# Reordering the expert stage of a mixture-of-experts kernel: gate and up ahead of the transposed product and down

**Profiler page.** How to read it: one execution, slowest core, us unless ns; L and a number is a source line. 1 busy time by engine, 2 the same in 40 slices (tenths; PEclk the granted TensorE clock), 3 DMA queues, 4 the chain that set the end, 5 groups by cost and what they waited for, 6 DMA issues and landing times.

```text
span 300.4 us, 5789 instructions
## 1 busy us (share of the span) xinstructions
PE 247.4 (82%) x1729; PEld 190.1 (63%) x1729; DVE 171.5 (57%) x522; ACT 134.1 (45%) x415; POOL 197.5 (66%) x263
## 2 busy tenths in 40 slices
PE   8678999999879688889999999999999967990000
PEld 4345655556456466678888888888888855870000
DVE  2788999999974266654455444544434432320195
ACT  2678898989851555533333333333333222220000
POOL 7565656666343777677878786877877878866200
PEclk9799999999999999999999999999999999897555
DMA  7999777974531487768777776777875555554699
GB/s 244 375 362 325 219 250 236 367 257 131 175 122 55 131 234 246 222 158 176 162 171 167 162 153 129 152 176 170 177 160 95 102 83 95 88 61 54 161 388 324
DMA packets 32542, 56.45 MB, mean 188 GB/s; under 512 B 3840, under 2 KB 19200, under 8 KB 32512
## 3 DMA queue, kind: packets, MB, share of 16 engines
q1 hardware_dynamic: 21952, 38.77, 39.6%
q0 software_dynamic: 10560, 17.31, 31.3%
HBM read 39.91 MB, written 16.15 MB: 187 GB/s over the span
## 4 chain that ended last, share of the span: by engine, by line
PE 37%; DVE 21%; issue 17%; DMA 11%; POOL 10%; ACT 2%; DVEq 0%; SPq 0%; POOLq 0%
PE ps L857 12%; PE ps L845 6%; DMA sum<-probs,index 5%; POOL sum L403 5%; DVE sbias L439 4%; DMA xe<-table,index 4%; POOL xe L392 4%; PE ps L823 4%; PE ps L838 3%; DVE tok_sb L608 3%; PE ps L831 2%; DVE slot_hot L511 2%; PE ps L702 2%; DVE tok_sb L482 2%; PE ps L715 2%
## 5 line engine op out<-in xcount | busy, mean ns | idle before, releaser
L403 POOL DMA_INDIRECT sum<-probs,index x52 | 81.7, 1572 | 22.4 <-issue 15.4
L392 POOL DMA_INDIRECT xe<-table,index x64 | 63.4, 991 | 23.7 <-issue 16.7
L857 PE MATMUL ps<-tok_sb,token_hot 128*128 128x256 bf16 x576 | 71.8, 275 | 0.0
L857 PEld LDWEIGHTS ps<-tok_sb,token_hot 128*128 128x128 bf16 x576 | 57.0, 99 | 9.2 <-issue 0.2
L845 PE MATMUL ps<-wgu_sb,xeT 128*128 128x192 f32 x256 | 53.2, 331 | 0.0
L674 ACT ACTIVATE probs<-ps 128x256 f32<-128x256 f32 x52 | 20.0, 384 | 73.9 <-PE ps L823 70.9
L571 DVE COPY hT<-ps 96x128 f32<-96x128 f32 x64 | 18.4, 287 | 47.5 <-PE ps L838 46.5
L593 DVE SCALAR_TENSOR_TENSOR h<-ps,xe,sg 128x96 f32<-128x96 f32 x64 | 20.2, 315 | 35.8 <-ACT sg L688 35.1
L845 PEld LDWEIGHTS ps<-wgu_sb,xeT 128*128 128x128 f32 x256 | 40.5, 192 | 0.1
L823 PE MATMUL ps<-wd_sb,hT 96*128 96x256 f32 x128 | 38.3, 380 | 0.5 <-DVE hT L571 0.5
L621 ACT ACTIVATE probs<-ps,sbias 128x256 f32<-128x256 f32 x64 | 29.5, 473 | 7.8 <-DVE sbias L439 7.8
(11 more groups left out here) (93 smaller groups left out, 349.4 us busy)
## 6 DMA issues: line engine op xcount, KB each, us to landing
wgu_sb<-in_wgu SPq DMA_DIRECT2D x32, 384.0 KB, 4.0
tok_sb<-in_tok SPq DMA_DIRECT2D x16, 384.0 KB, 5.7
wd_sb<-in_wd SPq DMA_DIRECT2D x32, 192.0 KB, 4.6
sum<-zeros SPq DMA_DIRECT2D x2, 2176.0 KB, 10.9
wgu_sb<-sum SPq DMA_DIRECT2D x16, 256.0 KB, 5.5
table<-row SPq DMA_DIRECT2D x16, 160.0 KB, 1.9
out_x<-tok_sb SPq DMA_DIRECT2D x8, 256.0 KB, 3.1
xe<-table,index POOLq DMA_INDIRECT x64, 3.1
```

The costliest lines, as they stand in the source:

```text
L392: pool.indirect_dma_start(xe[:, r, :], None, table, bass.IndirectOffsetOnAxis(ap=index[:, e:e + 1], axis=0)).then_inc(gathered[r], 16)
L403: pool.indirect_dma_start(sums[n], bass.IndirectOffsetOnAxis(ap=index[:, e:e + 1], axis=0), ye[:, k % YRING, :], None, compute_op=ALU.add) ...
L857: mm = pe.matmul(comb_ps(t % 2), token_hot[:, t % 2, k // PARTS, :], ye_parts[:, k // PARTS, k % PARTS, :], start=(k == 0), stop=(k == HOT ...
```

**Old kernel.**

| what | value |
|---|---|
| median of three runs | 304.84 us |
| profiled execution | 302.16 us |
| its span in the trace | 300.4 us |
| TensorE (PE) busy | 247.4 us, 82% |
| GpSimd (POOL) busy | 197.5 us, 66% |
| VectorE (DVE) busy | 171.5 us, 57% |
| ScalarE (ACT) busy | 134.1 us, 45% |
| chain that ended last | PE 37%, DVE 21%, issue 17%, DMA 11%, POOL 10% |

**Task.**

```python
x = x + xattn(layernorm(x), ctx, ctx)      # softmax over q^T k, 256 x 256 per sequence
n = layernorm(x)
probs = softmax(n @ router_weight)          # 64 experts
topw, topi = top_k(probs, 8); topw /= topw.sum(-1)
# every expert e gathers its tokens (xe), then
h  = silu(xe @ gate_proj[e]) * (xe @ up_proj[e])   # 256 -> 96
ye = h @ down_proj[e]                               # 96 -> 256
x = x + sum over a token's experts of weight * ye
```

**Patch.** TensorE's step had the order down, transpose of the gathered rows, transpose of h, gate and up. It gets the order transpose of the rows, gate and up, transpose of h, down. ScalarE's and VectorE's steps are ordered in the same way. ScalarE's copy of the middle part (`mid_ready`) moves one step later. Instructions, operands and buffers stay as they are.

```diff
@@ VectorE, step_e
+                if ok(1):
+                    e, a, r = s - 1, (s - 1) % 2, (s - 1) % XRING
+                    dve.wait_ge(sg_ready, e + 1)
...
+                                             ).then_inc(h_ready, 1)
+                if ok(4) and s - 4 < HOT:
...
                 if ok(3) and s - 3 < HOT:
...
-                if ok(1):
-                    dve.wait_ge(sg_ready, e + 1)
...
@@ ScalarE, step_e
+                if ok(0):
+                    act.activation(xeT[:, a, :], xeT_ps(a), ACT.Copy).then_inc(xeT_copied, 1)
+                if ok(1):
+                    act.activation(sg[:, a, :], gu_ps(a)[:, 0:INNER], ACT.Silu).then_inc(sg_ready, 1)
+                if ok(4) and s - 4 < HOT:
+                    e = s - 4
+                    act.wait_ge(rest_ready, e + 1)
+                    act.activation(ye_parts[:, e, 1, :], rest_ps, ACT.Copy).then_inc(mid_ready, 1)
                 if ok(3):
                     act.wait_ge(ye_ready, e + 1)
...
-                if ok(0):
-                if ok(3) and s - 3 < HOT:
-                if ok(1):
@@ TensorE, step_e
+                if ok(0):
+                        mm = pe.transpose(xeT_ps(a)[:, c * P:(c + 1) * P], xe[:, r, c * P:(c + 1) * P], ident[:, :])
+                if ok(1):
+                        mm = pe.matmul(gu_ps(a), xeT[:, a, c * P:(c + 1) * P],
...
+                if ok(2):
+                    pe.transpose(hT_ps, h[:, a, :], ident[:, :]).then_inc(hT_ready, 1)
                 if ok(3):
                     pe.matmul(ye_ps(e), hT[:, a, :], wd_sb[:, e % SLOTS, :], start=True, stop=True
                               ).then_inc(ye_ready, 1)
-                if ok(0):
-                if ok(2):
-                if ok(1):
```

More of the change, by code:

```diff
@@ L560, in step_e @@
                                              ).then_inc(comb_added, 1)
+                if ok(2):
+                    e, a = s - 2, (s - 2) % 2
+                    dve.wait_ge(hT_ready, e + 1)
+                    reused(dve, ye_ready, e, 2)
+                    dve.tensor_copy(hT[:, a, :], hT_ps).then_inc(hT_copied, 1)
+                if ok(1):
+                    e, a, r = s - 1, (s - 1) % 2, (s - 1) % XRING
+                    dve.wait_ge(sg_ready, e + 1)
+                    reused(dve, hT_ready, e, 2)
+                    dve.scalar_tensor_tensor(h[:, a, :], gu_ps(a)[:, INNER:2 * INNER],
+                                             xe[:, r, D + e:D + e + 1], sg[:, a, :], ALU.mult, ALU.mult
+                                             ).then_inc(h_ready, 1)
                 if ok(4) and s - 4 < HOT:
@@ L587, in step_e @@
                                       ).then_inc(token_hot_ready, 1)
-                if ok(1):
-                    e, a, r = s - 1, (s - 1) % 2, (s - 1) % XRING
-                    dve.wait_ge(sg_ready, e + 1)
[L592 to L595, removed]
             run(step_e)
@@ L664, in step_e @@
             def step_e(s, ok):
+                if ok(0):
+                    e, a = s, s % 2
+                    act.wait_ge(xeT_ready, e + 1)
+                    reused(act, gu_ready, e, 2)
+                    act.activation(xeT[:, a, :], xeT_ps(a), ACT.Copy).then_inc(xeT_copied, 1)
+                if ok(1):
+                    e, a = s - 1, (s - 1) % 2
+                    act.wait_ge(gu_ready, e + 1)
+                    reused(act, h_ready, e, 2)
+                    act.activation(sg[:, a, :], gu_ps(a)[:, 0:INNER], ACT.Silu).then_inc(sg_ready, 1)
[3 more added lines that the diff above has]
+                    act.activation(ye_parts[:, e, 1, :], rest_ps, ACT.Copy).then_inc(mid_ready, 1)
                 if ok(3):
@@ L674, in step_e @@
                         act.activation(ye[:, r, :], ye_ps(e), ACT.Copy).then_inc(ye_copied, 1)
-                if ok(0):
[L676 to L679, removed]
-                if ok(3) and s - 3 < HOT:
-                    e = s - 3
-                    act.wait_ge(rest_ready, e + 1)
-                    act.activation(ye_parts[:, e, 1, :], rest_ps, ACT.Copy).then_inc(mid_ready, 1)
-                if ok(1):
[L685 to L688, removed]
             run(step_e)
@@ L814, in step_e @@
                     pe.wait_ge(late_loaded[(s - 1 - EARLY) // LATE], 32)
+                if ok(0):
+                    e, a, r = s, s % 2, s % XRING
+                    pe.wait_ge(gathered[r], 16 * (e // XRING + 1))
+                    reused(pe, xeT_copied, e, 2)
+                    for c in range(DC):
+                        mm = pe.transpose(xeT_ps(a)[:, c * P:(c + 1) * P], xe[:, r, c * P:(c + 1) * P], ident[:, :])
+                    mm.then_inc(xeT_ready, 1)
+                if ok(1):
+                    e, a = s - 1, (s - 1) % 2
+                    pe.wait_ge(xeT_copied, e + 1)
+                    reused(pe, h_ready, e, 2)
+                    for c in range(DC):
+                        mm = pe.matmul(gu_ps(a), xeT[:, a, c * P:(c + 1) * P],
+                                       wgu_sb[:, e % SLOTS, c * 2 * INNER:(c + 1) * 2 * INNER],
+                                       start=(c == 0), stop=(c == DC - 1))
+                    mm.then_inc(gu_ready, 1)
+                if ok(2):
+                    e, a = s - 2, (s - 2) % 2
+                    pe.wait_ge(h_ready, e + 1)
+                    reused(pe, hT_copied, e, 1)
+                    pe.transpose(hT_ps, h[:, a, :], ident[:, :]).then_inc(hT_ready, 1)
                 if ok(3):
```

**Predicted.** TensorE was taken to bound the early expert steps, GpSimd's gathers and scatters the rest. Only the first scatter's wait counted: 304.84 - 1.0 = 303.8 us, stated as 303.6 us, range 301.0 to 306.5.

**Outcome.** The edit cost 1.0% of the run time.

The changed kernel's median is 307.44 us (305.73 to 311.41, 8 runs) beside 306.34 us for the kernel before (302.71 to 309.87, 8 runs). The ratio is 1.0102, 95% interval 1.0058 to 1.0146: about 1% slower by this ratio, while the medians differ by 1.1 us, 0.4%. The ratio leaves out runs more than 1.5% above a kernel's fastest, which keeps the four lowest of eight of the kernel before (302.71 to 304.97 us) and seven of eight of the changed kernel (305.73 to 309.1 us).

A forecast was written before the change was run, and what follows sets the result against it.

The forecast's parts named there:

- TensorE's wait for h: Early expert steps: 14 transposes waited 5.8 us in all for VectorE's h; most should go, about 0.3 us each step.
- The first scatter comes 1.0 us sooner: First scatter of the expert stage: its 1.34 us wait on ScalarE's down copy shrinks to 0.30 us, saving 1.0 us.
- From there on GpSimd sets the pace, and TensorE's lead turns into waits: After the first scatter: gather and scatter every 3.19 us, TensorE's step about 2.7 us; its lead becomes waits for gathers.
- 304.84 - 1.0 = 303.8 us, with a range up to 306.5: Whole kernel: 304.84 us less the first scatter's 1.0 us; 303.6 us said, range 301.0 to 306.5, chance 0.89 within 2%.
- A lowered clock is the way to a slower end: Expert stage: a dozen lowered-clock steps cost 15 us, slack hides 8.5, giving about 311 us; chance of slower 0.05.

**Why the prediction was wrong.**

The prediction was that TensorE's wait for h goes, that the first scatter then starts 1.0 us sooner, and that the kernel takes 304.84 - 1.0 = 303.8 us; it said 303.6 us, giving no reason for the last 0.2 us, with a range of 301.0 to 306.5 us. Measured were 307.44 us, beside 306.34 us for the kernel before.

The main cause of the measured 1% is not the new order, as far as the runs can tell. It is TensorE's clock in the last router step, ahead of every instruction that the change moves. From the start of the attention's last eight matmuls (L715, from `probs` and `vT`) to the first gather it took 12.5 us in the four traces where that clock fell to 1.2 GHz at about 85 to 86 us, and 9.3 us in the seven where it stayed at 2.4 GHz: 3.2 us on the chain that sets the end. On one chip all eleven runs of the kernel before were of a low mean clock (0.912 to 0.927), with a median of 308.69 us. With TensorE's small gaps in two router steps filled by spare matmuls the clock stayed full there in every trace, and the kernel before took 304.99 us, the changed kernel with the same filling 303.47 us.

All eight runs of the changed kernel in the result had a mean clock of 0.916 to 0.929. For the kernel before it is known only for the profiled run, 0.946; that its eight runs were a mixture is inferred from their two-group spread and from later runs, not seen. Nor does a trace show the kernel before, unfilled, with this fall: its three unfilled traces have the full clock, and the four with the fall are of the changed order. That the kernel before falls at the same place is inferred from its mean clocks and from what the filling took off its time.

- **"The first scatter comes 1.0 us sooner": right.** From first gather to first scatter took 32.66 us before and 31.65 us after, and 31.65 to 31.68 us in every other trace of the changed order. TensorE's wait for h fell from 5.8 to 0.9 us.
- **"From there on GpSimd sets the pace, and TensorE's lead turns into waits": right, but incomplete.** It missed that an earlier TensorE also moves the loads of late weights, which wait for its down results. Relative to the first scatter, the loads that follow it started at 4.06, 12.24, 20.42 us and so on, where it had been 1.27, 9.57, 17.75 us. Each scatter must wait for the one two before it, and one that meets a weight load can land late: up to 6.7 us after its start in the changed kernel, 5.9 us before, 3.9 us as the median of both. The waits beyond 0.3 us between the first scatter and the last gather added up to 6.4, 2.6 and 5.3 us in three traces of the changed kernel, and to 1.3 and 0.9 us in two of the kernel before; in the profiled pair the stretch from the first to the last scatter was 5.3 us longer. With the loads locked to the landing of a gather they were 0.8 us in the changed kernel. But with the gaps filled and the loads not locked they were 0.6 us in the changed kernel and 2.7 us in the kernel before. So this new wait can eat the 1.0 us and more in a single execution; whether the new order makes it longer on the whole is not shown.
- **"304.84 - 1.0 = 303.8 us, with a range up to 306.5": this step failed.** The sum took the median of three runs, from 302.71 to 309.87 us, for the base, and put at nothing a lowered clock ahead of the expert stage. The profile beside it (302.16 us) showed a full clock from 20 to 254 us. The runs' spread of 7 us is far larger than the forecast change, and was passed over. Eight runs of the kernel before had a median of 306.34 us, and 29 on another chip 307.94 us; the 22 of these with a mean clock under 0.935 had a mean of 308.41 us, above the range even without the change. In place of nothing the runs showed 3.2 us for this clock between the attention's last matmuls and the first gather, which left at 98.1 to 98.8 us and not at 94.1 to 94.4 us.
- **"A lowered clock is the way to a slower end": right engine, wrong place.** It was sought in the waits for gathers near 254 us, with a forecast of about 311 us in all. There TensorE has slack: some 8.5 us before the change, 10 us after it. It cost time some 160 us earlier, where TensorE's work releases the index list and with it the first gather.

What the change itself is worth: the unchanged pair had means of 307.28 us (12 runs, changed) and 307.14 us (29 runs, before). At like mean clocks, under 0.935, these were 307.92 and 308.41 us. With gaps filled and loads locked in both it was 303.15 against 303.50 us, with an uncertainty of 1.1 us. So it is worth nothing that these runs can tell from zero, and the forecast of 1.0 us lies within that. It stays open whether the change makes the lowered clock a little more frequent: by the mean clock, 2 of 24 runs of the changed kernel escaped it, and 11 of 53 of the kernel before, too few to tell.

The Trainium skill, page "TensorE: Matmul & The Clock Gate", Part 1, says that the clock follows TensorE's recent activity, and that the monitor runs freely and does not start with the kernel, so that the same kernel can meet it at different points. The traces fit this without showing it: the same eight matmuls of the last router step took 1.08 us in one execution and 1.87 us in another, with the same waits of 0.65 and 0.5 us ahead of them.

**What to carry to other kernels.**

Before a change of 1 us is forecast or judged, compare the spread of the runs and the granted clock ahead of the changed stage: here a clock that fell in some executions moved 3.2 us in instructions that the change does not touch. A small wait of TensorE at a point that gates a later stage can be worth filling: here seven spare matmuls in each of two steps took 3.7 us off a kernel of 308.7 us. When an engine off the critical path is moved, look at which transfers its semaphores start, and whether they now meet those that the path waits for. One trace is not enough for that: the scatters' extra waits were 6.4 us in one execution of the changed kernel and 2.6 us in the next.

**What the runs showed of the hardware.**

A scatter of 128 rows takes longer to land when a load of 576 KB (384 and 192 KB) starts at about the same time. The view of the scatters' line, kernel before, then changed kernel:

```profile
DMA to landing us min/median/max: 3.7/3.9/5.9
```

```profile
DMA to landing us min/median/max: 3.7/3.9/6.7
```

In the changed kernel's trace, the scatter issued at 133.70 us met a weight load at 134.52 us and landed after 6.7 us; the scatter that waits for it started at 141.21 us, with 1.47 us of wait. The seven scatters of this trace with a load starting within 1.4 us after them landed in 5.2 to 6.7 us. After the last weight load of the trace scatters landed in 3.7 to 4.2 us, except the very last, at 5.5 us. In the kernel before, four scatters with a load starting within 1.4 us after them took 5.1 to 5.9 us, and some with a load up to 1.5 us ahead of them were as late (5.3 to 5.8 us). The Trainium skill, page "DMA: Bandwidth & Descriptors", section "Queues, rings and completion order", says that each DMA engine takes turns between the queues that it has work for. The late landings beside weight loads agree with that; the runs do not show the turns themselves.

A fall of TensorE's clock to 1.2 GHz (granted clock 0.51 to 0.57 from 85 to 95 us) can come where its single waits in the 4 us ahead are no longer than 0.65 us. It did so in all four traces with these waits left open that are of the changed order, in none of the three of the order before, and in none of the four with the waits filled.
